# Moving one of sixteen scan states from the spread list to the turned list

### What is the reference?

```python
dBu = (dt * xc)[..., None] * Bm[:, :, None, :]
def step(h, inp):
    dA_t, dBu_t, C_t = inp
    h = dA_t * h + dBu_t
    return (h, jnp.einsum('bdn,bn->bd', h, C_t))
```

### Which lines change?

The list of spread states loses state 15, so that state 15 of each unit takes the turned way. `TURNED`, on which the counts of the semaphore waits rest, follows from the list.

```diff
-SPREAD = (0, 2, 4, 7, 8, 9, 13, 15)
+SPREAD = (0, 2, 4, 7, 8, 9, 13)


 def is_turned(s):
     return s % STATE not in SPREAD and s >= AHEAD
```

### What does the profiler show before the change?

The page is one execution under the profiler, slowest core; times in us unless marked ns, Lnnn a source line. Parts: engine busy times, 40 slices in busy tenths (PEclk is TensorE's granted clock), DMA queues, the critical chain, the costliest instruction groups (busy, mean ns, idle before and its releaser), DMA issues.

```text
span 1280.8 us, 16933 instructions
## 1 busy us (share of the span) xinstructions
PE 960.0 (75%) x5929; PEld 733.7 (57%) x5929; DVE 1052.4 (82%) x1420; ACT 859.5 (67%) x1504; POOL 941.5 (74%) x509
## 2 busy tenths in 40 slices
PE   4789999989989989999999777361735455977382
PEld 2366776776677677677677566351622233667372
DVE  6599999999999999999999999894058998464611
ACT  2799999999999999999999975320314333322130
POOL 3399999999999999999999988767352331425623
PEclk9899999999999999999999998655777775988586
DMA  5224424423422322332332334301130000000115
GB/s 154 70 88 120 131 88 120 134 88 112 135 92 80 101 91 83 101 91 84 100 91 83 93 91 132 130 8 53 56 111 1 0 1 0 1 1 23 41 55 148
DMA packets 76565, 101.91 MB, mean 80 GB/s; under 512 B 7256, under 2 KB 40920, under 8 KB 76096
## 3 DMA queue, kind: packets, MB, share of 16 engines
q1 hardware_dynamic: 73408, 94.46, 25.1%
q0 software_dynamic: 3072, 6.36, 1.4%
HBM read 85.49 MB, written 15.30 MB: 79 GB/s over the span
## 4 chain that ended last, share of the span: by engine, by line
DVE 39%; PE 22%; issue 19%; ACT 10%; POOL 8%; DMA 2%; POOLq 0%; DVEq 0%; SPq 0%; ACTq 0%
DVE r L1306 15%; DVE PS L1300 6%; ACT wo L799 4%; PE PS L673 3%; POOL dispatched L405 3%; ACT work L815 3%; PE PS L637 3%; DVE rows_out L554 3%; PE PS L616 2%; DVE stats L537 2%; PE PS L395 2%; DVE work L1387 2%; PE PS L384 2%; PE PS L1221 2%; POOL rstd L548 2%
## 5 line engine op out<-in xcount | busy, mean ns | idle before, releaser
L970 POOL TENSOR_TENSOR wi<-r,work 128x1024 f32<-128x1024 f32 x256 | 600.6, 2363 | 51.0 <-DVE r L1306 51.0
L1306 DVE TENSOR_TENSOR_SCAN r<-wo,PS 128x1024 f32<-128x1024 f32 x256 | 573.3, 2276 | 5.2 <-PE PS L616 0.6
L637 PEld LDWEIGHTS PS<-ident,wi 128*128 128x128 f32 x2048 | 234.3, 141 | 84.2 <-issue 66.3
L637 PE MATMUL PS<-ident,wi 128*128 128x128 f32 x2048 | 270.4, 276 | 4.5 <-POOL wi L970 3.5
L815 ACT ACTIVATE work<-work,bT 128x256 f32<-128x256 f32 x508 | 215.3, 496 | 0.2
L799 ACT ACTIVATE wo<-work,acols 128x510 f32<-128x510 f32 x256 | 169.1, 711 | 9.2 <-DVE r L1306 6.9
L799 ACT ACTIVATE wo<-x,acols 128x510 f32<-128x510 f32 x256 | 167.6, 711 | 2.0 <-DVE x L1285 1.3
L616 PE MATMUL PS<-ident,work 128*128 128x128 f32 x1016 | 137.4, 279 | 38.7 <-DVE r L1306 37.7
L616 PEld LDWEIGHTS PS<-ident,work 128*128 128x128 f32 x1016 | 112.6, 142 | 56.2 <-DVE r L1306 54.8
L673 PE MATMUL PS<-xT,w_misc 128*128 128x512 f32 x256 | 124.9, 605 | 1.9 <-ACT xT L574 1.7
L548 POOL TENSOR_TENSOR rstd<-var,minus_half 128x8 f32<-128x8 f32 (+1 forms) x24 | 54.6, 2277 | 95.7 <-DVE var L543 95.6
(11 more groups left out here) (191 smaller groups left out, 1713.3 us busy)
## 6 DMA issues: line engine op xcount, KB each, us to landing
work<-c_rows SPq DMA_DIRECT2D x256, 256.0 KB, 3.3
x<-x_in SPq DMA_DIRECT2D x8, 512.0 KB, 5.3
combined<-slots SPq DMA_DIRECT2D x4, 1024.0 KB, 6.1
r<-combined SPq DMA_DIRECT2D x8, 512.0 KB, 6.1
dispatched<-slots SPq DMA_DIRECT2D x2, 1040.0 KB, 7.4
work<-dispatched SPq DMA_DIRECT2D x8, 260.0 KB, 3.5
wi<-wi_in SPq DMA_DIRECT2D x1, 2048.0 KB, 8.2
wo<-wo_in SPq DMA_DIRECT2D x1, 2048.0 KB, 12.6
```

Of the source, the lines that this page charges most:

```text
L637: last = nc.tensor.matmul(y4[:, i, h, :], hC[:, s % RING, UT * h + P * i:UT * h + P * i + P], ident[:], start=(n == 0 and i % 2 == 0 and h ...
L970: nc.gpsimd.tensor_tensor(halves_of(hC[:, s % RING]), halves_of(hs[:, s % RING]), Cs[:, s % C_RING, :].rearrange("p (h t) -> p h t", h=1). ...
L1306: nc.vector.tensor_tensor_scan(hs[:, s % RING, way], dA[:, s % RING, way], flat(X[s % 2])[:, way], 0.0, ALU.mult, ALU.add).then_inc(sem("m ...
```

### How fast was the old version?

| what | value |
|---|---|
| profiled execution | 1282.65 us, span 1280.8 us |
| VectorE busy | 1052.4 us (82%) |
| TensorE matmuls busy | 960.0 us (75%) |
| GpSimd busy | 941.5 us (74%) |
| ScalarE busy | 859.5 us (67%) |

### Faster or slower?

The kernel now needs 0.98% more time.

The changed kernel takes 1293.36 us, the median of 6 runs (1289.88 to 1296.35), against 1281.47 us for the kernel before in the same series (1277.24 to 1283.99): a ratio of 1.0098, with a 95% interval of 1.0078 to 1.0117. It is about 12 us slower. The profiled execution has a span of 1294.5 us against 1280.8. It is the longest of the six, 1296.35 us, with a mean granted clock of 0.869 against 0.874 to 0.877 in the other five.

What follows compares the result with a forecast made beforehand. The prediction took ScalarE to bound the scan stage after the change: 14 units at 0.7 to 1.2 us more, 10 to 17 us, less 2.4 us in the last two, about 11 us more, so 1293 us, range 1284 to 1304 us.

Steps and rivals of the forecast that it cites:

- ScalarE becomes the bound: Scan stage: ScalarE goes from 45.4 to 47.1 us a unit and sets the pace; VectorE needs about 44.8 us.
- The price of the scalings: Scan stage, ScalarE: four added scalings take 1.70 us back to back in each unit, on top of 45.4 us.
- 0.7 to 1.2 us more a unit: Scan stage, 14 units: each longer by 0.7 us without idle time, up to 1.2 with some; 10 to 17 us together.
- The pace before: Scan stage of the kernel before: 124 scans in 360 us, 2.90 us a state, so about 46.45 us a unit.
- The transposes cost nothing: Scan stage, TensorE: eight transposes of 1.04 us replace one matmul; TensorE goes to some 43.6 us a unit, below ScalarE.
- The last two units end 1.2 us sooner each: Last two units: little or no preparation on ScalarE, VectorE still sets the pace; each about 1.2 us shorter, 2.4 us together.
- the part behind it: Behind the scans: nothing changes.
- The rival, VectorE stays the bound and the time falls to 1263 us: Scan stage: ScalarE's activations hold slack; 16 units save 1.2 us each, ending near 1263 us; faster by over 0.5%: chance 0.08.

### Why was the prediction right, and which of its steps missed?

**The main cause.** The kernel became about 12 us slower because the change moved work from VectorE, which had been the fullest engine by less than a microsecond a unit, to ScalarE, which had less room than the work it received. Adding ScalarE's four scalings alone to the kernel before, with everything else left as it was, gave 1292.83 us (ratio 1.0088, 1.0053 to 1.0123); the change as a whole gave 1293.36 us (1.0098, 1.0078 to 1.0117). With three of the four scalings left out of the changed kernel it took 1270.73 us (0.9935, 0.9911 to 0.9959), faster than before. In the profiled execution TensorE's clock had a part in it, which fell behind waits for the late ScalarE and again in the last units, as told below. That the scalings alone and the whole change come out so close is in part chance: the 13 stretches from the table load ahead of Silu in unit 0 to the one in unit 13 grew by 14.6 us with the scalings alone and by 10.2 us with the change, and the stretch behind them shrank by 1.6 us and grew by 3.2 us.

**ScalarE becomes the bound: right.** The units are of two kinds that alternate. In the kernel before, VectorE filled 46.01 us of a unit of 46.33 and ScalarE 45.39. In the changed one ScalarE fills 46.67 us of 47.13 and VectorE only 45.14, and ScalarE's share of the chain that ended last rises from 10% to 42%. With the product put back on VectorE and the scalings kept on ScalarE such a unit still took 47.13 us, though the longer kind took 48.45 us at a clock of 0.96 against 47.61 at 1.00.

**The price of the scalings: too high.** The prediction added 1.70 us for four to 45.4 us of work on ScalarE and got 47.1 us a unit without any idle time. From the first one's start to the last one's end they do take 1.70 us, but only 1.60 us from the first one's start to that of the next activation, which overlaps the last. ScalarE's busy time in a unit rose by less still, from 45.39 to 46.67 us and in the longer kind from 46.12 to 47.52. In the shorter kind 0.46 us of idle time stayed, and so the unit took 47.13 us after all. The Trainium skill, ScalarE: Activation LUTs, section What ACT_TABLE_LOAD costs, has 0.833 ns an element, about 186 ns of fixed time and some 93 ns for a per-partition operand, with an overlap of about 93 ns between instructions in a row; worked out from it, an estimate, one takes 492 ns, four in a row take 1.69 us from start to end, and 1.60 us where another activation follows. The trace agrees: one is 497 ns on average in the changed kernel, four take 1.69 to 1.71 us, and 1.60 us to the next start.

**0.7 to 1.2 us more a unit: inside the range, but only with a cost that the prediction did not hold.** The table load ahead of Silu comes once a unit, and from that of unit 0 to that of unit 13 the mean unit went from 46.86 to 47.64 us, or 0.78 us. The pace before had been put at 46.45 us, since the steps in a window were counted whole; it is 46.86, from two kinds of units of 46.3 and 47.4 us. The gain in length is not even either: the shorter kind went to 47.1 us, the longer kind only from 47.4 to 47.6, and three units went to 48.40. In those TensorE's matmuls run at the lower clock behind a wait of 2.2 us for ScalarE. They are 1.3 us longer each than their undisturbed kind, 3.8 us together, which no term of the prediction held; without these the mean gain in length would be 0.49 us. With eight transposes of the identity put into that wait the same units took 47.1 us.

**The transposes cost nothing: right.** The prediction let TensorE go up by about 0.7 us a unit and stay off the path. At full clock TensorE was busy 42.95 and 43.85 us in the two kinds of units of the changed kernel, against 43.06 and 43.80 before. The transposes alone, added to the kernel before, gave 1277.37 us (0.9980, 0.9965 to 0.9995).

**The last two units end 1.2 us sooner each: wrong.** This was the step that missed: it took VectorE for the engine that sets the pace there and had no term for TensorE's clock. The stretch from the last Silu load, in unit 13, to the end of the last eviction went from 110.25 to 113.42 us, 3.2 us longer where 2.4 us less were expected. Its two whole units, from first scan to first scan and for the last unit from first scan to last, are these, before and then after (stretch, length, busy time of TensorE, its weight loads, VectorE, ScalarE and GpSimd, granted clock, and what the DMA moved):

```profile
708.71:758.74 50.03, 38.09 (x267) 31.83 (x267) 47.14 (x31) 43.29 (x82) 47.16 (x24) 0.93 0.33 92
758.74:802.22 43.48, 30.02 (x226) 26.73 (x224) 42.60 (x25) 26.43 (x50) 36.95 (x17) 0.92 0.41 115
```

```profile
717.94:774.47 56.53, 47.16 (x279) 38.48 (x280) 46.48 (x30) 46.87 (x92) 47.51 (x24) 0.79 0.27 79
774.47:817.55 43.08, 32.35 (x219) 29.75 (x218) 41.39 (x23) 28.68 (x56) 36.83 (x17) 0.80 0.42 121
```

Unit 15 had 1.2 us less work on VectorE and ended only 0.4 us sooner; with three of the four scalings left out as well it took 43.19 us, so VectorE's work alone does not set its length. Unit 14 took 6.5 us more, at a granted clock of 0.79 against 0.93. The chain that ended last runs through TensorE there without a break for 14.6 us, and TensorE is busy the whole time from 730 to 740 us (start, duration, engine and line, and last the stretch from 730 to 740 us in the columns above):

```profile
729.71 1.35 PE PS L637 x8
731.06 1.71 PE PS L616 x8
732.76 2.00 PE PS L687 x2
734.77 1.90 PE PS L637 x8
736.66 1.71 PE PS L616 x8
738.37 2.00 PE PS L687 x2
740.37 1.90 PE PS L637 x8
742.27 0.43 PE PS L621
742.70 1.62 PE PS L703 x8
...
730.00:740.00 10.00, 10.00 (x36) 6.63 (x34) 7.62 (x5) 6.18 (x12) 10.00 (x8) 0.52 0.27 82
```

Eight of the transposes of L616 take 1.91 us from start to end here (1.71 as a step of the chain) and 1.04 us at full clock. An estimate from this: at full clock the 14.6 us would be some 8 us, so the lower clock is large enough to account for the 6.5 us. It may account for less, since at full clock another chain could end last. With three of four scalings left out unit 14 took 50.3 us at 0.90, with the scalings alone added to the kernel before 50.3 us at 0.90, and in the changed kernel with eight transposes of the identity ahead of TensorE's wait for ScalarE 54.5 us at 0.84. What brought the clock down at 730 us, and kept it there, was not isolated.

The total came out at 1293.36 us against 1293 predicted because misses offset one another. In the profiled executions the part up to the last Silu load grew by 12.1 us where 13.3 us stood in the middle of the range, the last stretch by 3.2 us where 2.4 us less were expected, and the part behind it took 1.6 us less where no difference was expected. That makes 13.7 us for 10.9, and the medians lie 11.9 us apart. The closeness of the total is luck.

**The rival, VectorE stays the bound and the time falls to 1263 us: did not happen.** It needed slack in ScalarE's activations. With only one of the four scalings, so that ScalarE had 45.47 us to do in a unit, the kernel took 1270.73 us (0.9935, 0.9911 to 0.9959), and there GpSimd was already busy for the whole 45.92 us of the shorter unit and ScalarE for 46.32 us of the 46.42 of the longer. The mean unit went from 46.86 to 46.26 us, a gain of 0.6 us where VectorE had 1.2 us less to do. So even with ScalarE's addition nearly free, only a part of VectorE's gain arrived.

### What carries over to other kernels?

When several engines are busy above 95% of a stage, compare what a move takes from one with the room that the receiver has left, in microseconds for one period of the pipeline: here 0.9 us of room in one kind of unit and 1.3 us in the other, for 1.6 us of work. With most of that work left out, the gain was 0.6 us a unit for 1.2 us taken from VectorE. Take the period from two marks of the trace that come once per period, not from a count of steps in a window, and look at both kinds of periods if they alternate. A late engine can also cost TensorE its clock: behind a wait that had grown from 1.3 to 2.2 us, four times of seven, the next matmuls ran at the lower clock, and in three of these the unit was 1.3 us longer.

### What did the runs show of the hardware that was not expected?

Behind a wait of TensorE of 2.23 us the granted clock fell four times out of seven. Where it fell, the four matmuls of 512 columns took 2.9 to 3.5 us in place of 1.88, and in the three cases inside the full stretches the unit took 1.3 us more. The Trainium skill, TensorE: Matmul & The Clock Gate, section HAM oscillation — how this bites in real kernels, describes waits of TensorE for a DMA, of about 3 to 5 us, after which the next matmuls start at the lower clock. The trace agrees for the three units of 48.40 us in that the matmuls behind the wait ran slower; the wait here was for ScalarE, and shorter.

Work that TensorE does for nothing can be free or better: eight transposes of the identity in each unit left the kernel at 0.9980 of its time (0.9965 to 0.9995), and in the profiled run the stretch that ended in unit 1 had full clock where the kernel before had 0.96. Whether the clock is the reason for the 2.5 us was not isolated.
